# The end of a row loop written apart: the last row normalised with tokens on partitions

### Which function is being tuned?

```python
x = x + _L0_conv_ref(_ln_c(x), ...)      # row LSTM over 64 rows: gates i, f, o, g by convolutions
t = _to_tokens(x)
t = t + _L0_ffn_ref(_ln_t(t), W, V, gamma, beta)
...
def _L0_ffn_ref(x, W, V, gamma, beta):
    Wx = jnp.einsum('bti,hi->bth', x, W)
    flat = Wx.reshape(B * T, H)
    mean, var = jnp.mean(flat, axis=0), jnp.var(flat, axis=0)
    Wx = ((flat - mean) * jax.lax.rsqrt(var + BN_EPS) * gamma + beta).reshape(B, T, H)
    def step(yt, wx_t):
        yt = jax.nn.sigmoid(wx_t + yt @ V.T)
        return (yt, yt)
    _, ys = jax.lax.scan(step, y0, jnp.swapaxes(Wx, 0, 1))
```

### What was edited?

The loop over t ends at row 63's gates (t = 63); what three further steps did is written out behind it. In the last row the copy of h, its difference and their f16 halves, which only a next row would use, are left out. The last row is transposed into two PSUM banks, its statistics go to s_ps[0], and it is normalised there with tokens on partitions by eight VectorE operations with a mean and a factor for each partition; TensorE transposes it back, and ScalarE and VectorE split it. The results of rows 62 and 63 go to buffers of their own (late_stage). Row 62's low half on GpSimd now stands ahead of the root of row 63's variance. VectorE aggregates the first 61 rows' batch statistics within row 63 and writes them as one entry; the last aggregation takes 7 entries. The load of slice 0 is cut in two (rows 0 to 31, and 32 to 60) between the stores of rows 61, 62 and 63.

```diff
+        late_stage = [[bc[1][:, j, h * N:(h + 1) * N] for h in range(2)] for j in range(2)]
+        by_token = diffs
+        last_moments = s_ps[0][:, 0:BLOCKS * 2].rearrange("c (i s) -> c i s", s=2)
+        last_ps, back_ps = [p_ps, gate_ps[0]], [gate_ps[1], gate_ps[2]]
...
-            for t in range(-LEAD, H + 3):
+            for t in range(-LEAD, H):
                 one(t)
+        last_row, row_before, row_two_before = (Row(t // PERIOD, t % PERIOD) for t in (H - 1, H - 2, H - 3))
...
         def _(sp):
...
             rows(sp, row)
+            for half in range(2):
+                store_wx(row_two_before, half)
+            store_x1(last_row)
+            sp.wait_ge(wx_out[0], 16 * (H - 3))
+            load_slice(0, 0, H // 2, early_in)
+            for half in range(2):
+                store_wx(row_before, half, late_stage[0])
+            load_slice(0, H // 2, H - 3, early_in)
+            for half in range(2):
+                store_wx(last_row, half, late_stage[1])
             sp.wait_ge(wx_out[0], 16 * H)
             sp.wait_ge(wx_out[1], 48 * H)
...
-                load_slice(ws, 0 if ws else H - 2, H, slice_in)
+                load_slice(ws, 0 if ws else H - 3, H, slice_in)
...
         def _(pe):
...
+            def ffn_product(bank, half):
+                c = slice(half * N, (half + 1) * N)
+                parts = [(wf[0], yn[0][:, c]), (wf[0], yn[1][:, c]), (wf[1], yn[0][:, c])]
+                for n, (w, v) in enumerate(parts):
+                    ins = nc.tensor.matmul(bank[:, :], w, v, start=(n == 0), stop=(n == len(parts) - 1))
+                return ins
...
             rows(pe, row)
+            pe.wait_ge(x1_done, 2 * H)
+            pe.wait_ge(block_done, 2 * (H - 1))
+            pe.wait_ge(var_done[2], H - 1)
+            by_block = x1[last_row.p].rearrange("c (p i) -> c i p", i=BLOCKS)
+            for half in range(2):
+                for i in range(4):
+                    ins = nc.tensor.transpose(last_ps[half][:, i * C:(i + 1) * C], by_block[:, 4 * half + i, :], ident)
+                ins.then_inc(tr_done, 1)
+            pe.wait_ge(nlo_done[2], H - 1)
+            pe.wait_ge(ev_done, 2 * (H - 2))
+            for half, bank in enumerate((q_ps, gate_ps[3])):
+                ffn_product(bank, half).then_inc(ffn_done, 1)
+            for half in range(2):
+                for i in range(4):
+                    n = 4 * half + i
+                    pe.wait_ge(last_normed, n + 1)
+                    ins = nc.tensor.transpose(back_ps[half][:, i * C:(i + 1) * C], by_token[:, n * C:(n + 1) * C], ident)
+                ins.then_inc(last_back, 1)
+            pe.wait_ge(last_lo, 2)
+            pe.wait_ge(ev_done, 2 * (H - 1) - 1)
+            for half, bank in enumerate((s_ps[1], q_ps)):
+                ffn_product(bank, half).then_inc(ffn_done, 1)
...
         def _(act):
...
-                    gate_h(r, 0)
-                    gate_d(r, 0)
+                    if t < H - 1:
+                        gate_h(r, 0)
+                        gate_d(r, 0)
...
             rows(act, row)
+            act.wait_ge(normed_done[2], H - 1)
+            act.wait_ge(ffn_done, 2 * (H - 2))
+            nc.scalar.copy(yn[0], normed[2]).then_inc(nhi_done[2], 1)
+            for half, bank in enumerate((q_ps, gate_ps[3])):
+                act.wait_ge(ffn_done, 2 * (H - 2) + half + 1)
+                unscaled(late_stage[0][half], bank)
+            for half in range(2):
+                act.wait_ge(last_back, half + 1)
+                nc.scalar.copy(yn[0].rearrange("c (p i) -> c i p", i=BLOCKS)[:, 4 * half:4 * half + 4, :],
+                               back_ps[half][:, :].rearrange("c (i p) -> c i p", i=4)).then_inc(last_hi, 1)
+            for half, bank in enumerate((s_ps[1], q_ps)):
+                act.wait_ge(ffn_done, 2 * (H - 1) + half + 1)
+                unscaled(late_stage[1][half], bank)
...
         def _(pool):
...
             rows(pool, row)
-            pool.wait_ge(bn_step, 2)
+            normalize(row_before, 2, x1[row_before.p])
+            pool.wait_ge(nhi_done[2], H - 1)
+            nc.gpsimd.tensor_tensor(yn[1], normed[2], yn[0], ALU.subtract).then_inc(nlo_done[2], 1)
+            pool.wait_ge(var_done[2], H)
+            nc.gpsimd.tensor_tensor(token[0][:, 1, 0, :], var[0][:, 1, :], halves[:, 1, :], ALU.pow).then_inc(rs_done, 1)
+            pool.wait_ge(bn_step, 4)
             nc.gpsimd.tensor_tensor(bn_s, bn_t, half, ALU.pow).then_inc(bn_step, 1)
...
         def _(dve):
...
+            def gather_rows():
+                dve.wait_ge(bn_done, 2 * (H - 3))
+                step(nc.vector.bn_aggr(bn, bn_parts[:, 0:2 * (H - 3), :].rearrange("c r s -> c (r s)")), bn_step, 1)
+                entry = bn_parts[:, 2 * (H - 3) - 1, :].rearrange("c (p k) -> c p k", p=2)
+                count = (H - 3) * ROW / 2
+                nc.vector.memset(entry[:, :, 0], count)
+                for p in range(2):
+                    nc.vector.tensor_copy(entry[:, p, 1:2], bn[:, 0:1])
+                    ins = nc.vector.tensor_scalar(entry[:, p, 2:3], bn[:, 1:2], count, None, ALU.mult)
+                ins.then_inc(bn_step, 1)
...
+                if t == H - 1:
+                    gather_rows()
...
             rows(dve, row)
+            for part in range(2):
+                dve.wait_ge(tr_done, 2 * (H - 1) + part + 1)
+                ins = block_stats(last_row, 2, last_ps[part], 4 * part)
+            step(ins, block_done, 2 * H - 1)
+            token_stats(last_row, 2, 0, 16 * (H + 2), last_moments)
+            for part in range(2):
+                bn_half(row_two_before, part)
+            dve.wait_ge(rs_done, H + 3)
+            for i in range(BLOCKS):
+                nc.vector.tensor_scalar(by_token[:, i * C:(i + 1) * C], last_ps[i // 4][:, i % 4 * C:(i % 4 + 1) * C],
+                                        token[0][:, 1, 1, i:i + 1], token[0][:, 1, 0, i:i + 1], ALU.subtract,
+                                        ALU.mult).then_inc(last_normed, 1)
+            for part in range(2):
+                bn_half(row_before, part, late_stage[0])
+            for part in range(2):
+                dve.wait_ge(last_hi, part + 1)
+                own = [y.rearrange("c (p i) -> c i p", i=BLOCKS)[:, 4 * part:4 * part + 4, :] for y in yn]
+                nc.vector.tensor_tensor(own[1], back_ps[part][:, :].rearrange("c (i p) -> c i p", i=4), own[0],
+                                        ALU.subtract).then_inc(last_lo, 1)
+            for part in range(2):
+                bn_half(last_row, part, late_stage[1])
             dve.wait_ge(bn_done, 2 * H)
-            step(nc.vector.bn_aggr(bn, bn_parts.rearrange("c r s -> c (r s)")), bn_step, 1)
+            step(nc.vector.bn_aggr(bn, bn_parts[:, 2 * (H - 3) - 1:, :].rearrange("c r s -> c (r s)")), bn_step, 3)
...
```

More of the change, by code:

```diff
@@ L187, in build @@
         early_in, slice_in = sem("early_in"), sem("slice_in")
+        last_normed, last_back, last_hi, last_lo = (sem(s) for s in ("last_normed", "last_back", "last_hi", "last_lo"))
         slice_out = [sem(f"slice_out{ws}") for ws in range(SLICES)]
@@ L235, in load_x @@
             def load_x(r, t):
-                if t is None or t >= PERIOD:
+                if t >= PERIOD:
                     sp.wait_ge(x1_done, r.count(2, -6))
@@ L241, in load_xt, with store_wx @@
             def load_xt(r, t):
-                if t is None or t >= 1:
+                if t >= 1:
                     sp.wait_ge(stats_done[1], r.count(1))
                 sp.dma_start(xt, xt_d[bass.ds(r.count(1), 1), :, :].rearrange("r c n -> c (r n)")).then_inc(xt_in, 16)
-            def store_wx(r, half):
+            def store_wx(r, half, at=stage):
                 sp.wait_ge(ev_done, r.count(2, half + 1))
-                src = stage[half].rearrange("c (s n) -> c s n", n=SC)
+                src = at[half].rearrange("c (s n) -> c s n", n=SC)
                 first = half * SLICES // 2
@@ L257, in store_wx, with store_x1 @@
                                      src[:, a - first:b - first, :]).then_inc(wx_out[half], 16)
+            def store_x1(r):
+                sp.wait_ge(x1_done, r.count(2, 2))
+                src = x1[r.p].rearrange("c (s n) -> c s n", s=SLICES)
+                for dst in (out_d, x1_d):
+                    sp.dma_start(dst[:, :, bass.ds(r.count(1), 1), :].rearrange("c s r n -> c s (r n)"),
+                                 src).then_inc(x1_out[r.p], 16)
             def store_stats(r):
@@ L282, in row @@
                 if stats1:
-                    load_x(r + 3, None if t is None else t + 3)
+                    load_x(r + 3, t + 3)
                 if tokens:
[L285 to L293, removed]
+                    store_x1(r + -1)
                 if late:
@@ L299, in row @@
                 if tokens:
-                    spread_stats(r, 2, r + -1, None if t is None else t - 1)
+                    spread_stats(r, 2, r + -1, t - 1)
                 if spread1:
```

(81 more changed lines are left out.)

### What does the profiler show before the change?

How to read it: one execution, slowest core, us unless ns; L and a number is a source line. 1 busy time by engine, 2 the same in 40 slices (tenths; PEclk the granted TensorE clock), 3 DMA queues, 4 the chain that set the end, 5 groups by cost and what they waited for, 6 DMA issues and landing times.

```text
span 1799.7 us, 38244 instructions
## 1 busy us (share of the span) xinstructions
PE 1628.5 (90%) x13820; PEld 1414.9 (79%) x13820; DVE 1233.5 (69%) x4010; ACT 1288.3 (72%) x2242; POOL 1303.6 (72%) x595
## 2 busy tenths in 40 slices
PE   0799999999999999999999999999999998397760
PEld 0688888888888888888888888888888887285650
DVE  5577777777777777777777777777777766496760
ACT  1677777777777777777777777777777777296650
POOL 2788888888888888888888888888888886200100
PEclk9999999999999999999999999999999999598885
DMA  3456666666666666666666666666666654759999
GB/s 126 153 198 209 208 218 221 220 221 217 213 210 212 211 213 219 221 221 210 198 224 204 212 218 220 221 221 217 211 211 211 212 177 127 271 160 260 213 208 197
DMA packets 318270, 373.98 MB, mean 208 GB/s; under 512 B 46480, under 2 KB 268048, under 8 KB 301072
## 3 DMA queue, kind: packets, MB, share of 16 engines
q1 hardware_dynamic: 300432, 336.69, 55.2%
q0 software_dynamic: 16512, 33.55, 10.3%
q10 hardware_dynamic: 1152, 1.45, 0.2%
HBM read 223.75 MB, written 135.32 MB: 200 GB/s over the span
## 4 chain that ended last, share of the span: by engine, by line
PE 86%; DMA 5%; DVE 3%; POOL 1%; issue 1%; ACT 1%; ACTq 0%; DVEq 0%; POOLq 0%; SPq 0%
PE gate_ps L386 55%; PE s_ps L364 18%; PE q_ps L411 5%; PE gate_ps L444 4%; PE p_ps L399 3%; DMA out<-slices 2%; PE p_ps L444 1%; DMA wx_scratch<-slices 1%; DMA slices<-wx_scratch 1%; DVE gate_ps L878 1%; DMA slices<-stats_scratch 1%; POOL slices L649 1%; DMA slices<-w_ss 0%; ACT slices L622 0%; POOL slices L656 0%
## 5 line engine op out<-in xcount | busy, mean ns | idle before, releaser
L386 PE MATMUL gate_ps<-slices 128*128 128x256 f16 x9120 | 1112.7, 273 | 5.0 <-ACT gate_ps L567 5.0
L386 PEld LDWEIGHTS gate_ps<-slices 128*128 128x128 f16 x9120 | 893.9, 98 | 135.8 <-ACT gate_ps L567 6.8
L364 PE MATMUL s_ps<-slices 128*128 128x256 f16 x3048 | 418.3, 273 | 43.7 <-POOL slices L684 43.7
L654 POOL TENSOR_TENSOR slices<-slices 128x1024 f32<-128x1024 f32 x128 | 301.8, 2358 | 131.0 <-DMA slices<-stats_scratch 131.0
L578 ACT ACTIVATE gate_ps<-gate_ps,extra 128x512 f32<-128x512 f32 x384 | 287.5, 749 | 130.9 <-PE gate_ps L386 130.9
L364 PEld LDWEIGHTS s_ps<-slices 128*128 128x128 f16 x3048 | 299.4, 98 | 79.7 <-issue 44.5
L656 POOL TENSOR_TENSOR slices<-slices 128x1024 f32<-128x1024 f32 x128 | 302.1, 2360 | 10.0
L567 ACT COPY gate_ps<-s_ps 128x512 f32<-128x512 f32 x512 | 287.8, 562 | 4.0 <-PE s_ps L364 3.9
L649 POOL TENSOR_TENSOR slices<-slices 128x16 f32<-128x16 f32 x67 | 194.6, 2904 | 98.7 <-DVE slices L788 91.9
L804 DVE TENSOR_TENSOR gate_ps<-gate_ps,extra 128x512 f32<-128x512 f32 x128 | 89.6, 700 | 155.4 <-ACT gate_ps L578 155.4
L799 DVE TENSOR_TENSOR extra<-gate_ps,extra 128x512 f32<-128x512 f32 x128 | 88.6, 692 | 122.6 <-ACT gate_ps L578 122.5
(11 more groups left out here) (90 smaller groups left out, 1921.2 us busy)
## 6 DMA issues: line engine op xcount, KB each, us to landing
slices<-stats_scratch SPq DMA_DIRECT2D x128, 1024.0 KB, 5.3
slices<-xt SPq DMA_DIRECT2D x64, 512.0 KB, 7.6
slices<-x SPq DMA_DIRECT2D x64, 512.0 KB, 3.7
out<-slices SPq DMA_DIRECT2D x64, 512.0 KB, 4.9
x_scratch<-slices SPq DMA_DIRECT2D x64, 512.0 KB, 5.8
wx_scratch<-slices SPq DMA_DIRECT2D x128, 256.0 KB, 4.6
out<-slices POOLq DMA_DIRECT2D x8, 4096.0 KB, 45.4
slices<-wx_scratch SPq DMA_DIRECT2D x4, 4096.0 KB, 13.0
```

The costliest lines, as they stand in the source:

```text
L364: last = nc.tensor.matmul(s_ps[k % 2][:, 0:HALF].rearrange("c (j b) -> c j b", b=GB), w, v, start=(n == 0), stop=(n == len(parts) - 1))
L386: last = nc.tensor.matmul(pairs(gate_ps[k][:, :], q), w, v, start=False, stop=(n == len(steps) - 1), skip_group_check=True)
L654: nc.gpsimd.tensor_tensor(normed[ln], shape(src), shape(bc[ln][:, 1, :]), ALU.subtract).then_inc(centred[ln], 1)
```

### How long did it take before?

| what | before |
|---|---|
| time, median of 3 (lowest, highest) | 1802.55 us (1801.6, 1802.81) |
| time of the profiled execution | 1801.56 us |
| its span | 1799.7 us |
| TensorE busy | 1628.5 us (90%) |
| VectorE, ScalarE, GpSimd busy | 1233.5, 1288.3, 1303.6 us |
| load of a slice of wx, 4,096 KB, issue to landing | 13.0 us |
| a store of half a row of wx, 256 KB, issue to landing | 4.6 us |
| reading statistics back, 1,024 KB, issue to landing | 5.3 us |

### What was predicted before the run?

TensorE bounds the row loop until the last gates, then one serial chain to the first warm-up sigmoid; its steps run to stores landing about 1550 instead of the sigmoid at 1565.43, gain 15.4: 1787.1 us, between 1783.5 and 1790.5.

### What happened to the run time?

Run time went down by 0.79%.

| what | before | after |
|---|---|---|
| time, median | 1802.07 us (4 runs, 1800.86 to 1802.81) | 1787.02 us (4 runs, 1786.74 to 1789.56) |
| ratio, 95% interval | | 0.9921 [0.9906, 0.9935] |
| time of the profiled execution | 1801.56 us | 1789.56 us |
| its span | 1799.7 us | 1787.8 us |
| last h begun to first warm-up sigmoid begun | 38.96 us (1526.47 to 1565.43) | 24.09 us (1528.28 to 1552.37) |

The kernel became 15 us faster. The profiled execution of the changed kernel is the slowest of its four; its last h comes 1.81 us later than before, a delay that is there already in the first 100 us (TensorE had run 371 matmuls by then before, 354 after). So positions are compared by their distance from the last h, which is 14.87 us shorter to the first sigmoid. What lies behind the sigmoid took 233.4 to 235.5 us in the eight profiles of this study and shows no trend.

What follows compares the result with a forecast made beforehand.

Steps and rivals of the forecast that it cites:

- x1 earlier by 1.9 us: Last row's x1: with copies of h and differences dropped, it ends near 1527.9 instead of 1529.8 (-1.9 us).
- Root 0.5 us nearer to x1: Last row's statistics: variance ready near 1532.3, GpSimd on row 62's low half until 1533.0, root about 1536 instead of 1538.4.
- Root to the last product in about 4.6 us: Last row's normalisation: 1.8 us for eight VectorE operations, 3 for the rest; product at about 1540.6, where 15.2 us passed before.
- Product to bn_ready: Behind the last product: no 13.68 us store wait, aggregation of 7 entries about 0.2 us; ready near 1546.7.
- The last stores end last: Last row's stores: issued 1542.8 to about 1547.5 behind the slice load's second part, landing about 1550, releasing the sigmoid last.
- the forecast's case: End of the chain: last stores stand behind the slice load's second part and land about 1550, after bn_ready near 1546.7.
- The way to the other side: Last stores queue 14 us behind the load, pre-gathering delays last gates 4.2: about 1806 us; same 0.03, slower 0.02.

Runs made afterwards that it cites:

- run 371: Not a run label: in the first 100 us TensorE had run 371 matmuls before the change, 354 after.

### Why was the prediction right, and where it was right by luck?

The main cause of the 15 us: the serial stretch from the last h (the last gate product of the row loop) to the first warm-up sigmoid fell from 38.96 to 24.09 us. The largest part of this that was tried apart is that the last row's statistics no longer go through DRAM and two GpSimd passes: with that alone put back, the kernel took 1792.33 instead of 1787.02 us, and the stretch was 5.4 us longer. The pre-gathered batch statistics are worth 2.4 us of the stretch: without them the kernel took 1789.76 us, though single runs of the two overlap. Own buffers and the divided load, put alone into the kernel before, shortened the stretch by 1.5 us (1801.01 against 1801.63 us, which the runs alone do not tell apart). Two more parts were read from the traces and not tried apart. The root (the factor for each token, a power on GpSimd) came 3.85 us nearer to the last h, 8.07 instead of 11.92 us behind it; its start was set by row 62's low half on GpSimd, not by x1, the row's result that the statistics are taken from. And the last row's two products now go to two PSUM banks, so that the second does not wait for the evacuation of the first: from the first product's start to the end of the second evacuation it is 3.47 us, against 4.44 us with only own buffers and the divided load in the kernel before. These parts need not add up, since chains run side by side.

The forecast was 1787.1 us and a gain of 15.4 us; measured were 1787.02 us and 15 us. Step by step:

- **x1 earlier by 1.9 us**, because the copies of h, which only a next row uses, fall away: 1.88 us. Right, but it bought little: the variance was ready 1.56 us before GpSimd could take up the power, so by estimate at most 0.3 us of it reached the root.
- **Root 0.5 us nearer to x1**: it came 1.97 us nearer. That GpSimd is held by row 62's low half was right to a tenth of a microsecond (its end was forecast 6.5 us behind the last h and came 6.48 behind). The power was taken at the 2.90 us of 16 columns, but the new one has 8 and took 1.64.
- **Root to the last product in about 4.6 us** (its terms were 1.8 for the eight operations on tokens and 3 for everything else, which add up to 4.8): it took 9.30. This is the step that failed. No row of the kernel before showed these terms. The eight operations took 2.64 us (1536.39 to 1539.03). The order of things was right; the 3 us for transposes, copies back, split and row 62's statistics were not. Each of the two copies and two subtractions wrote f16 at steps of 16 bytes and took 2.35 us, and one copy and both subtractions stood one after another, 7.14 us. With the same elements written four neighbours at a time they took 0.59 and 0.64 us, the product came 4.41 us earlier, and the whole step took 5.12 us. The Trainium skill's page "SBUF — State Buffer" (section "Door 1: The DMA port swizzle") says that SBUF works in lines of 16 bytes, and that full bandwidth needs at least two consecutive accesses in a line. The runs agree as far as they go (one and four in a line were tried, not two): one f16 in each line cost 4.6 ns an element (2.35 us by 512), four in a line 1.2 ns (0.59 us by 512).
- **Product to bn_ready (the batch statistics finished) in 6.1 us, without a store wait**: 6.16 (1545.65 to 1551.81). Right; the aggregation of 7 entries took 0.34, not 0.2 us.
- **The last stores end last, 23.5 us behind the last h, held up by the second part of the load of slice 0**: the first half is right, the store landed 0.45 us behind the batch statistics. The load was not what held it: moved behind the stores it left the stretch at 24.12 us. Because the product came 3.2 us later than forecast (17.37 us behind the last h, not 14.1), the load, issued at 1540.13 and landed 8.6 us later, was through when the last store was issued at 1549.55. With the faster copies the forecast's case came about, the product 12.96 us behind the last h: the sigmoid came 23.41 us behind the last h, released by a store that had stood behind the load, while the batch statistics had been ready for 5.1 us.

So the total was right by luck, for a reason that the sum did not contain: the step that was too short by 4.7 us, of which the earlier root gave 1.5 us back, ran beside a store queue that would have held the start anyway to within 0.7 us. The Trainium skill's page "DMA: Bandwidth & Descriptors" (section "Two DMAs through the same engine are not ordered") says that the descriptors of one queue on one engine start in order. The trace fits that: behind the 1,856 KB load the last store took 5.67 us on the chain, with the load issued after it 2.17 us.

The way to the other side, no gain at all, needed two things. That the last stores would again queue 14 us did not happen: the last one took 2.15 us. That the pre-gathering would delay the last gates did not happen either: the second i gate's product began 6.60 us ahead of the last h with it and without it, and the h of the half row before 11.7 us ahead with it, without it and in the kernel before.

A reader of the chain of waits before could have taken its 13.68 us of store wait for the cost to be removed. With only that removed the stretch fell by 1.5 us, since the other operand, the last row's first product, was ready only 1.4 us before that wait ended.

### What carries over to other kernels?

The chain of waits names the path that came last, not how close the next one is. Before a long wait is counted as gain, look up when the other operand of the waiting operation was ready. At the end of a loop, store what the next stage waits for ahead of prefetches on the same queue. When a transposed result is laid back into interleaved order, let the innermost loop write neighbouring elements, and price such an operation by its write step, not by its size.

### What did the runs show of the hardware?

- ScalarE's copy and VectorE's subtraction of 128x512 to f16 took 2.35 us each on average with writes at steps of 16 bytes and 0.59 and 0.64 us with four neighbours at a time. Reading PSUM at steps of 512 bytes in the second case cost nothing that shows: ScalarE's copy of h, 128x512 read from PSUM in order, took 0.59 us in the kernel before.
- GpSimd's power took 0.55 us on 1 column, 1.64 on 8 and 2.90 on 16: about 0.16 us a column ((2.90 - 1.64) by 8).
- TensorE's granted clock at the end of the loop was higher after the change. Busy time of the engines over the stretch from about the last h to the first sigmoid, for before (columns: stretch, length, busy time and count of each engine, granted clock, DMA share, GB/s):

```profile
1527.00:1565.00 38.00, 8.08 (x20) 2.55 (x20) 13.33 (x34) 6.65 (x9) 15.02 (x8) 0.53 0.66 223
```

and for after:

```profile
1529.00:1552.00 23.00, 8.50 (x28) 3.88 (x28) 15.53 (x44) 8.48 (x7) 6.67 (x5) 0.70 0.88 297
```

The mean of 0.53 is nearly all at the lower of the two levels (1.2 GHz), that of 0.70 partly at 2.4 GHz. Four transposes of the last row took 1.12 us before, where TensorE had been idle for 4.90 us, and 0.71 and 0.61 us after, where it had been idle for 3.02 us. The idle time does not tell them apart: with the faster copies and the load issued last they took 1.12 and 1.06 us, again after 3.02 us, in 3 us at a granted clock of 0.50, against 0.94 in the changed kernel. The changed kernel's line, and then that of the other:

```profile
1529.76 0.71 PE L470 MATMUL p_ps<-extra,slices 128*128 128x128 f32 x4 [3.02 <-DVE slices L885]
```

```profile
1528.03 1.12 PE L470 MATMUL p_ps<-extra,slices 128*128 128x128 f32 x4 [3.02 <-DVE slices L885]
```

The variance was ready 4.87 us behind the last h at the higher clock and 5.35 us at the lower, so it gave about 0.5 us, which the forecast had not counted. GpSimd was the later one there in both, so it gained nothing.
